# A transformer tower on eight cores: the first two groups' convolution sums placed in PSUM banks, bias products waited for at their first use, and a new order of steps

## The chip, the cores and the metric

The kernel runs on all 8 cores of one Trainium2 chip. Each core takes an eighth of the batch, and no core waits for another. The metric is device time in microseconds (us) of the slowest core. TensorE is called PE, VectorE DVE, ScalarE ACT, GpSimd POOL, and SyncE SP (it issues the DMAs here).

## The reference

128 images of 3x224x224 are cut into 196 patches each and go through one layer: patch embedding, a Mamba-2 block with a gate, and a mixture of a shared and three routed experts (two of them used per token).

```python
h = patches @ W.T + b + pos                        # 768 -> 192
# Mamba block on layernorm(h), itself normed again
zxbcdt = x_norm @ in_proj_w                        # z 384, x 384, B and C 64 each, dt 6
xBC = silu(causal_conv1d(xBC, conv_w, conv_b))     # 4 taps, along the tokens
dt = softplus(dt + dt_bias)
h_t = h_t-1 * exp(dt * A) + dt * x * B;  y = h_t . C   # per head; the kernel writes it as masked products
y = (y + x * D) * silu(z); y = y * rsqrt(mean(y*y)) * rms_w; y = y @ out_proj_w
h = h + x + (y * sigmoid(x_norm @ gate_w + gate_b)) @ out_w + out_b
# experts on layernorm(h)
h = h + shared(x) + sum_e w_e * expert_e(x)        # expert: silu(x @ gate) * (x @ up) @ down, 192 -> 384 -> 192
```

## The kernel before

A core works on 8 groups of two images (392 tokens). Products are done in float16, each operand split into a high and a low half; ACT makes the high halves, DVE or POOL the low ones. Every group passes some 110 steps, and a step issues its own work on each of the engines that take part in it. The written-out list SCHEDULE (PROLOGUE, then ORDER repeated for each round t, then EPILOGUE) gives one order of (step, group) pairs; each engine walks that list and issues its own share in that order, so an engine that waits holds up whatever it has behind. In a full round the front of group t, the scan of group t-1 and the experts of group t-2 are mixed.

The steps that matter here, with the lines of the kernel before:

- `biasa`, `bias`: PE multiplies the layer norm's bias with the projection weights (L1334, L1338) into the bank gate 0; DVE turns that into `pbias`, `dtbias`, `gbias` (L946 to L952) and signals `bias_ready`. DVE then waits for its own signal, and ACT waits for it at the end of its share of `bias`.
- `wproj`: ACT and DVE split the projection weights (L852, L854; L914, L917).
- `norm1`, `xn1`, `ta`, `tb`: moments on DVE, roots on POOL (L553, L555), shift on DVE (L1006), normed rows on ACT (L720), transposes on PE, split again (L651, L1018, L1021).
- `piece0` to `piece10`: expert weights, loaded into three buffers (`ft`, `fh`, `acc`) in turn; ACT makes the high half (L846), POOL the low one (L533), then SP loads the next piece into that buffer.
- `x0`, `x1`, `x2`, `bc`: projection on PE, ACT copies it with its bias to `xpad` (L689) and writes the first tap to `conv` (L694). `conv0` to `conv3`: DVE adds the other three taps in place (L1085), ACT takes the silu (L740, L748). `xpad` and `conv` are tensors in SBUF.
- `z0` to `z2`, `ga`, `gb`: the other projections; ACT reads them with their bias.
- `soft0` to `soft11`: softplus on small DVE instructions. `cum`, `cpart`: running sums of dt*A, transposed, copied by ACT to `cum_rows` (L702), stored to DRAM by SP and loaded back broadcast to all partitions (L467, L473). `cb0` to `cb5`: ACT takes the decays (L801, L802); `w0` to `w5`: DVE makes the weights (L1121); `y0` to `y2`: PE's scan products (L1537, L1540), which DVE finishes (L1134).
- `split`: high and low half of the patches (ACT L643, POOL L540). `embed0`, `embed1`: the embedding products.
- `f0` to `f12`, `h0` to `h11`, `d00` to `d31`: experts. Their results lie in the PSUM banks gate 0 and 1, up 0 and 1, and down, which nothing else uses but the bias products (gate 0) and 64 remaining rows of the embedding (up 0), both at the start.

All other products share three banks (`mix`), given out in turn along SCHEDULE: a product waits until what stood in its bank has been read.

Of the kernel before, what the change touches and what calls it, by code (L numbers as in the profile page):

```python
# [70 lines left out]
for name, width in (("ln_w", 2), ("ln_b", 2), ("rms_w", NI), ("conv_w", 4 * TAPS), ("conv_b", 4), ("D", NI), ("gate_b", 2),  # L71
# [17 lines left out]
    embed0 cb0 embed1 norm1 f0 cb1 g1 h0 g0 f1 xn1 w0 h1 xt3 w1 xt2 f2 comb0 cb2 h2 f3 xt0 cb3 h3 w2 ta comb1 tb  # L89
    comb2 w3 cb4 comb3 f4 cb5 f5 xt1 dt w4 h4 w5 d00 y0 y1 soft0 soft1 y2 h5 soft2 x0 f6 s0 s1 s2 comb4 comb5 conv0  # L90
    comb6 f7 d01 h6 comb7 x1 h7 comb8 soft3 x2 comb9 soft4 d10 f8 oa conv1 soft5 h8 gate gb ob f9 soft6 glow soft7
    d11 h9 conv2 soft8 ss soft9 ow0 h10 f10 f11 soft10 ow1 h11 norm2 soft11 ga f12 d20 split z0 cum xn2 d21 z1 d30
    cpart t2a t2b bc d31 store z2 base conv3 route keep
# [31 lines left out]
PROLOGUE = """
    embed0@0 scales@0 embed1@0 biasa@0 bias@0 norm1@0 wproj@0 piece0@0 piece1@0 xn1@0 piece2@0 ta@0 tb@0 dt@0
    piece3@0 piece4@0 soft0@0 piece5@0 soft1@0 x0@0 piece6@0 z0@0 soft2@0 z1@0 x1@0 soft3@0 split@1 x2@0 conv0@0
    soft4@0 z2@0 gb@0 soft5@0 soft6@0 piece7@0 bc@0 soft7@0 soft8@0 soft9@0 piece8@0 soft10@0 base@0 soft11@0
    conv1@0 cum@0 cpart@0 conv2@0 piece9@0 piece10@0 conv3@0 cb0@0 embed0@1 embed1@1 xt2@0 xt1@0 xt3@0 norm1@1 cb1@0
    g0@0 g1@0 ga@0 w0@0 xt0@0 xn1@1 cb2@0 cb3@0 w1@0 split@2 wout@0 w2@0 w3@0 cb4@0 y0@0 ta@1 tb@1 cb5@0 y1@0 w4@0  # L130
    x0@1 w5@0 s0@0 x1@1 s1@0 dt@1 y2@0 soft0@1 x2@1 soft1@1 s2@0 z0@1 z2@1 oa@0 conv0@1 soft2@1 conv1@1 ob@0 soft3@1
    gate@0 soft4@1 soft5@1 bc@1 glow@0 z1@1 soft6@1 soft7@1 ss@0 base@1 soft8@1 soft9@1 ow0@0 ow1@0 conv2@1 norm2@0
    soft10@1 embed0@2 soft11@1 gb@1 xn2@0 embed1@2 xt1@1 cum@1 cpart@1 norm1@2 t2a@0 xt0@1 t2b@0 xn1@2 ga@1 conv3@1
    xt2@1 xt3@1 f0@0 ta@2 tb@2 route@0 h0@0 comb0@0 f1@0 g1@1 g0@1 cb0@1 h1@0 cb1@1 dt@2 w0@1 w1@1 f2@0 cb2@1 h2@0
    w2@1 comb1@0 f3@0 y0@1 soft0@2 cb3@1 h3@0 f4@0 cb4@1 w3@1 soft1@2 cb5@1 d00@0 soft2@2 w4@1 x0@2 w5@1 x1@2
    soft3@2 s0@1 comb2@0 comb3@0 soft4@2 comb4@0 conv0@2 y1@1 h4@0 y2@1 f5@0 soft5@2 h5@0 d01@0 s1@1 soft6@2 z0@2
    s2@1 comb5@0 soft7@2 f6@0 f7@0 h6@0 x2@2 oa@1 soft8@2 conv1@2 h7@0 comb6@0 ob@1 bc@2 soft9@2 soft10@2 gate@1
    comb7@0 f8@0 glow@1 f9@0 h8@0 ss@1 soft11@2 comb8@0 comb9@0 keep@0 d10@0 split@3 ow0@1 h9@0 d11@0 ow1@1 h10@0
    f10@0 norm2@1 f11@0 h11@0 f12@0 d20@0 z2@2 cum@2 xn2@1 d21@0 z1@2 cpart@2 conv2@2 d30@0 t2a@1 store@0 t2b@1 gb@2
    d31@0 base@2 keep@1 ga@2 conv3@2 route@1  # L140
""".split()
EPILOGUE = """
    xt0@7 xt1@7 g1@7 comb0@6 f0@6 h0@6 g0@7 cb0@7 f1@6 w0@7 h1@6 cb1@7 xt3@7 f2@6 comb1@6 cb2@7 h2@6 w1@7 comb2@6
    xt2@7 comb3@6 cb3@7 w2@7 w3@7 f3@6 h3@6 comb4@6 cb4@7 w4@7 f4@6 y0@7 store@6 h4@6 y1@7 w5@7 h5@6 cb5@7 f5@6 s0@7
    d00@6 f6@6 y2@7 comb5@6 s1@7 d01@6 comb6@6 s2@7 f7@6 comb7@6 h6@6 comb8@6 comb9@6 d10@6 ob@7 h7@6 oa@7 gate@7
    f8@6 glow@7 ss@7 h8@6 ow0@7 ow1@7 norm2@7 f9@6 h9@6 d11@6 f10@6 xn2@7 h10@6 f11@6 d20@6 keep@7 t2a@7 t2b@7 h11@6
    d21@6 f0@7 h0@7 f12@6 f1@7 route@7 h1@7 d30@6 f2@7 h2@7 f3@7 h3@7 comb0@7 d31@6 comb1@7 f4@7 comb2@7 h4@7
    comb3@7 f5@7 h5@7 d00@7 comb4@7 comb5@7 h6@7 comb6@7 comb7@7 f6@7 h7@7 f7@7 comb8@7 d01@7 h8@7 f8@7 comb9@7
    d10@7 f9@7 h9@7 d11@7 f10@7 h10@7 d20@7 f11@7 f12@7 h11@7 d21@7 d30@7 d31@7 store@7
# [1617 lines left out]
```

## Time and profile before

| | |
|---|---|
| time, three runs | 513.67 us median (511.45 to 514.35) |
| profiled execution, slowest core (4) | span 514.6 us |
| spans of the cores | 506.9 to 514.6 us |
| PE busy | 463.2 us, 90% |
| DVE busy | 398.6 us, 77% |
| ACT busy | 381.9 us, 74% |
| POOL busy | 263.5 us, 51% |
| DMA | 29.96 MB, mean 58 GB/s |

The profile comes from one execution of its own. For it no time outside the trace is given; its own time is taken as the span of its slowest core, 514.6 us, which is 0.9 us above the median of the runs. The page cuts the span into 40 slices of 12.9 us and shows each engine's busy tenths in them; PE's row is 3755758899999999999999999999999998998995, and PEclk, the granted clock in tenths of full speed, 9758868989 in the first ten.

### The profile page before, as it was taken

The numbers are of one execution on the slowest core, as the hardware profiler recorded it, in microseconds if no ns is written. First come the engines' busy times: TensorE is split into PE (matmuls) and PEld (weight loads), VectorE is DVE, ScalarE is ACT, GpSimd is POOL, SyncE is SP. The second block draws the span as 40 slices with busy tenths as digits, with TensorE's granted clock in tenths as the row PEclk, the third lists the DMA queues.
The fourth block names the chain that finished last, engine by engine and source line by source line (L and its number), as shares of the span: only waits on it lengthen the run. The fifth ranks groups of instructions, "written<-read, shape, count | busy, mean of one in ns | idle before, by whom it ended". The sixth has DMA issues, their size and how long they took to land. (4 is left out here: it accounts for less than half of the span.)

```text
span 514.6 us, 11752 instructions; the slowest of 8 cores (506.9 to 514.6 us)
## 1 busy us (share of the span) xinstructions
PE 463.2 (90%) x4184; PEld 328.2 (64%) x4184; DVE 398.6 (77%) x1000; ACT 381.9 (74%) x836; POOL 263.5 (51%) x266
## 2 busy tenths in 40 slices
PE   3755758899999999999999999999999998998995
PEld 3732545756577766866786668676877674765564
DVE  4348978778887998599859986899789968864653
ACT  3159598588958986898699968996899768736531
POOL 4087756415773465436564656455644632752332
PEclk9758868989999999999999999999999999998999
DMA  7934522020006000330023001300120003000100
GB/s 223 296 97 117 112 86 93 3 97 1 1 3 211 2 2 1 96 117 3 1 99 115 3 1 64 149 1 2 34 87 2 3 1 119 2 2 2 53 1 29
DMA packets 11035, 29.96 MB, mean 58 GB/s; under 512 B 1648, under 2 KB 2736, under 8 KB 10976
## 3 DMA queue, kind: packets, MB, share of 16 engines
q1 hardware_dynamic: 10976, 29.20, 17.8%
q8 instruction: 34, 0.56, 0.5%
q14 instruction: 25, 0.20, 0.2%
HBM read 24.25 MB, written 2.48 MB: 52 GB/s over the span
## 5 line engine op out<-in xcount | busy, mean ns | idle before, releaser
L614 POOL TENSOR_TENSOR fh_lo<-fh,fh_hi 128x384 f16<-128x384 f32 (+1 forms) x96 | 92.5, 965 | 124.9 <-ACT fh_hi L835 124.8
L1085 DVE SCALAR_TENSOR_TENSOR conv<-xpad,cols,conv 128x392 f32<-128x392 f32 x96 | 78.2, 815 | 4.8 <-ACT conv L694 2.3
L1670 PE MATMUL down<-down_hi,fh_hi 128*128 128x192 f16 (+1 forms) x300 | 74.1, 247 | 5.2 <-DVE acc L1292 4.1
L1672 PE MATMUL down<-down_hi,fh_lo 128*128 128x192 f16 (+1 forms) x300 | 73.9, 246 | 0.0
L1671 PE MATMUL down<-down_lo,fh_hi 128*128 128x192 f16 (+1 forms) x300 | 73.9, 246 | 0.0
L835 ACT ACTIVATE fh_hi<-fh 128x384 f16<-128x384 f32 (+1 forms) x96 | 50.3, 524 | 11.5 <-DVE fh L1278 8.3
L1292 DVE SCALAR_TENSOR_TENSOR acc<-down,comb,acc 128x192 f32<-128x192 f32 (+1 forms) x75 | 28.8, 413 | 19.5 <-PE down L1672 18.6
L801 ACT ACTIVATE decay<-cum_all,ncum 98x196 f32<-98x196 f32 x96 | 43.0, 448 | 1.0 <-DVE wgt L1121 0.6
L828 ACT ACTIVATE ft<-gate 128x384 f32<-128x384 f32 (+1 forms) x56 | 27.5, 492 | 19.9 <-PE gate L1653 11.9
L1121 DVE SCALAR_TENSOR_TENSOR wgt<-decay,gm 98x588 f32<-98x588 f32 x48 | 38.5, 804 | 1.9 <-ACT decay L802 1.6
L540 POOL TENSOR_TENSOR pat_lo<-patches,pat_hi 128x1152 f16<-128x1152 f32 x14 | 33.3, 2401 | 8.8 <-ACT pat_hi L643 8.8
L1670 PEld LDWEIGHTS down<-down_hi,fh_hi 128*128 128x128 f16 (+1 forms) x300 | 29.5, 98 | 12.3 <-issue 6.1
L1278 DVE TENSOR_TENSOR fh<-ft,up 128x384 f32<-128x384 f32 (+1 forms) x56 | 31.0, 554 | 8.1 <-ACT ft L828 6.7
L802 ACT ACTIVATE decay<-cum_all,ncum 98x98 f32<-98x98 f32 x96 | 35.1, 365 | 0.0
L1645 PE MATMUL gate<-fa_hi,wga_hi 128*128 128x384 f16 (+1 forms) x96 | 32.5, 338 | 2.1 <-issue 1.6
L1647 PE MATMUL gate<-fa_lo,wga_hi 128*128 128x384 f16 (+1 forms) x96 | 32.1, 334 | 0.0
L1648 PE MATMUL gate<-fb_hl,wgb_hi 128*128 128x384 f16 (+1 forms) x96 | 32.0, 334 | 0.0
L1646 PE MATMUL gate<-fa_hi,wga_lo 128*128 128x384 f16 (+1 forms) x96 | 32.0, 334 | 0.0
L1646 PE MATMUL up<-fa_hi,wua_lo 128*128 128x384 f16 (+1 forms) x96 | 31.9, 332 | 0.0
L1647 PE MATMUL up<-fa_lo,wua_hi 128*128 128x384 f16 (+1 forms) x96 | 31.9, 332 | 0.0
L1645 PE MATMUL up<-fa_hi,wua_hi 128*128 128x384 f16 (+1 forms) x96 | 31.9, 332 | 0.0
L1648 PE MATMUL up<-fb_hl,wub_hi 128*128 128x384 f16 (+1 forms) x96 | 31.9, 332 | 0.0
(294 smaller groups left out, 1533.7 us busy)
## 6 DMA issues: line engine op xcount, KB each, us to landing
patches<-in_patches SPq DMA_DIRECT2D x14, 576.0 KB, 5.1
cum_all<-cum_scratch SPq DMA_DIRECT2D x24, 300.1 KB
out<-acc SPq DMA_DIRECT2D x8, 288.0 KB, 5.2
acc<-h SPq DMA_DIRECT2D x7, 288.0 KB, 2.5
patches<-in_patches SPq DMA_DIRECT2D x6, 192.0 KB, 6.8
cum_all<-in_w SPq DMA_DIRECT2D x2, 547.0 KB, 9.7
ft<-in_experts_gate SPq DMA_DIRECT2D x2, 384.0 KB, 3.2
fh<-in_experts_up SPq DMA_DIRECT2D x2, 384.0 KB, 3.2
```

The source lines that it names most:

```text
L614: gp.tensor_tensor(fh_lo[:, e % 2, k, c], fh[:, (t - 1) % 2, c], fh_hi[:, e % 2, k, c], ALU.subtract).then_inc(flo_ready.sem, 1)
L801: A(decay[:, h % 2, s, 0:TOKENS], cum_all[:, h, t0:t0 + TOKENS], ACT.Exp, bias=ncum[:, c:c + 1])
L835: A(fh_hi[:, e % 2, k, c], fh[:, (t - 1) % 2, c], ACT.Copy).then_inc(fhi_ready.sem, 1)
L1085: ins = V.scalar_tensor_tensor(out, xpad[:, k, :, tap:tap + TOKENS], col["conv_w"][:, TAPS * k + tap:TAPS * k + tap + 1], out, ALU.mult, A ...
L1121: V.scalar_tensor_tensor(wgt[:, h, :, :].rearrange("p s n -> p (s n)"), decay[:, h % 2, :, :].rearrange("p s n -> p (s n)"), 1.0, gm[:, :, ...
L1645: M(out[w], gua_hi[w][:, cols], fa_hi[:, c], start=not opens, stop=False, skip_group_check=True)
L1646: M(out[w], gua_lo[w][:, cols], fa_hi[:, c], start=False, stop=False, skip_group_check=True)
L1647: M(out[w], gua_hi[w][:, cols], fa_lo[:, c], start=False, stop=False, skip_group_check=True)
L1648: ins = M(out[w], gub_hi[w][:, cols], fb_hl[:, c], start=False, stop=opens, skip_group_check=True)
L1670: M(out, hi, down_hi[:, w], start=(k == 0), stop=False, skip_group_check=True)
L1671: M(out, hi, down_lo[:, w], start=False, stop=False, skip_group_check=True)
L1672: ins = M(out, lo, down_hi[:, w], start=False, stop=(k == NF - 1), skip_group_check=True)
```

## The change

1. `conv_of(g, k)`: for groups 0 and 1 (`PSUM_CONVS = 2`) the convolution's sums stand in PSUM, in gate 0, up 0, gate 1 and down for k = 0 to 3; from group 2 on in SBUF as before. ACT's first tap is written there, DVE's three taps read and write there, ACT's silu reads there. `xpad` stays in SBUF.
2. PE waits, in group 0's first two expert steps and first `down` step, until group 1's silus have read those banks.
3. The waits for `bias_ready` at the end of `bias` are gone from ACT and DVE; ACT waits for it where it first uses a bias, in `x`, `z`, `ga` and `gb` of group 0.
4. PROLOGUE, ORDER and EPILOGUE are rewritten. The pairs are the same, in another order. No instruction is added or taken away, the 30 table loads of ACT included; SP's queue holds the same DMAs in the same order.
5. `x_dt` waits for `dta_ready` in whichever `xt` step comes first.

```diff
+PSUM_CONVS = 2
-    embed0@0 scales@0 embed1@0 biasa@0 bias@0 norm1@0 wproj@0 piece0@0 piece1@0 xn1@0 piece2@0 ta@0 tb@0 dt@0
+    embed0@0 embed1@0 scales@0 wproj@0 norm1@0 biasa@0 bias@0 piece0@0 xn1@0 piece1@0 piece2@0 ta@0 tb@0 piece3@0 dt@0
...
+        conv_ps = gate_ps[0], up_ps[0], gate_ps[1], down_ps
+
+        def conv_of(g, k):
+            if g < PSUM_CONVS:
+                return conv_ps[k][:, 0:T].rearrange("p (s t) -> p s t", s=SEQS)
+            return conv[:, k, :, :]
...
+                if g == 0:
+                    act.wait_ge(bias_ready, 1)
...
-                A(conv[:, k, :, :], xpad[:, k, :, 0:TOKENS], ACT.Identity, bias=col["conv_b"][:, k:k + 1],
+                A(conv_of(g, k), xpad[:, k, :, 0:TOKENS], ACT.Identity, bias=col["conv_b"][:, k:k + 1],
...
-                act.wait_ge(bias_ready, 1)
...
-                dve.wait_ge(bias_ready, 1)
...
-                out = conv[:, k, :, :]
+                out = conv_of(g, k)
...
+                if g == 0 and t < 2:
+                    pe.wait_ge(silu_ready.sem, silu_ready.at(PSUM_CONVS - 1, t + 2))
...
+                if g == 0 and n == 0:
+                    pe.wait_ge(silu_ready.sem, silu_ready.at(PSUM_CONVS - 1, 4))
```

ACT's queue in the prologue, from the normed rows of group 0 (`rows`) to the patches of group 1 (`pat_hi`). Names are outputs and inputs: `down_hi`, `wga_hi`, `wgb_hi` are pieces, `xpad` and `conv` the projection x0, `zs` z0 and z1. Before:

```order
L846 ACTIVATE down_hi<-ft 128x768
L846 ACTIVATE down_hi<-fh 128x768
L720 ACTIVATE rows<-h,small,roots 128x192 x4
L846 ACTIVATE down_hi<-acc 128x768
L651 ACTIVATE xa_hi<-mix 128x392
L651 ACTIVATE xb_hl<-mix 64x392
L846 ACTIVATE wga_hi<-ft 128x768
L846 ACTIVATE wgb_hi<-fh 128x768
L790 ACTIVATE sp<-sp 98x24
L846 ACTIVATE wga_hi<-acc 128x768
L689 ACTIVATE xpad<-mix,pbias 128x2x196
L694 ACTIVATE conv<-xpad,cols 128x392
```

and now:

```order
L866 ACTIVATE down_hi<-ft 128x768
L736 ACTIVATE rows<-h,small,roots 128x192 x4
L866 ACTIVATE down_hi<-fh 128x768
L866 ACTIVATE down_hi<-acc 128x768
L665 ACTIVATE xa_hi<-mix 128x392
L665 ACTIVATE xb_hl<-mix 64x392
L866 ACTIVATE wga_hi<-ft 128x768
L810 ACTIVATE sp<-sp 98x24
L866 ACTIVATE wgb_hi<-fh 128x768
L705 ACTIVATE xpad<-mix,pbias 128x2x196
L710 ACTIVATE gate<-xpad,cols 128x392
L866 ACTIVATE wga_hi<-acc 128x768
```

The rows stand ahead of the second piece, x0 stands ahead of the sixth (`wga_hi<-acc`), and its first tap goes to the bank gate.

DVE's queue from the first convolution of group 0 to its last. Before:

```order
L1085 SCALAR_TENSOR_TENSOR conv<-xpad,cols,conv 128x392 x3
L1052 TENSOR_SCALAR sp<-sp 98x24
L1054 SCALAR_TENSOR_TENSOR sp<-sp 98x24 x4
L1056 SCALAR_TENSOR_TENSOR sp<-sp 98x24
L1060 SCALAR_TENSOR_TENSOR dth<-sp 98x24
L1012 SCALAR_TENSOR_TENSOR small<-small,roots 128x4
L1063 TENSOR_TENSOR dta<-dth,aneg 98x24
L1085 SCALAR_TENSOR_TENSOR conv<-xpad,cols,conv 128x392 x3
L1075 TENSOR_SCALAR ncum<-mix 98x4x6
L1085 SCALAR_TENSOR_TENSOR conv<-xpad,cols,conv 128x392 x6
```

and now:

```order
L1102 SCALAR_TENSOR_TENSOR gate<-xpad,cols,gate 128x392 x3
L1071 SCALAR_TENSOR_TENSOR sp<-sp 98x24 x4
L1073 SCALAR_TENSOR_TENSOR sp<-sp 98x24
L1077 SCALAR_TENSOR_TENSOR dth<-sp 98x24
L1080 TENSOR_TENSOR dta<-dth,aneg 98x24
L1092 TENSOR_SCALAR ncum<-mix 98x4x6
L1029 SCALAR_TENSOR_TENSOR small<-small,roots 128x4
L1102 SCALAR_TENSOR_TENSOR up<-xpad,cols,up 128x392 x3
L1102 SCALAR_TENSOR_TENSOR gate<-xpad,cols,gate 128x392 x3
L1102 SCALAR_TENSOR_TENSOR down<-xpad,cols,down 128x392 x3
```

The running sums (`ncum`) now stand ahead of the second convolution, and the convolutions' third operand and output are banks.

ACT's queue in the prologue where patches (`pat_hi`) and group 1's normed activations (`xa_hi`, `xb_hl`) are split, among group 0's decays. Before:

```order
L643 ACTIVATE pat_hi<-patches 128x1152 x2
L801 ACTIVATE decay<-cum_all,ncum 98x196
L802 ACTIVATE decay<-cum_all,ncum 98x98
L801 ACTIVATE decay<-cum_all,ncum 98x196
L802 ACTIVATE decay<-cum_all,ncum 98x98
L651 ACTIVATE xa_hi<-mix 128x392
L651 ACTIVATE xb_hl<-mix 64x392
```

and now:

```order
L657 ACTIVATE pat_hi<-patches 128x1152 x2
L665 ACTIVATE xa_hi<-mix 128x392
L665 ACTIVATE xb_hl<-mix 64x392
L821 ACTIVATE decay<-cum_all,ncum 98x196
L822 ACTIVATE decay<-cum_all,ncum 98x98
```

The split of group 1's normed activations (`xa_hi`, `xb_hl`) now stands ahead of the fifth head's decays.

## Rows read from the trace of the kernel before

**Rows 1.** Spans and granted clock of a fast core and the slowest.
```profile
core 0: 507.6 us, clock 0.949
core 4: 514.6 us, clock 0.950
```

**Rows 2.** Busy: PE, PEld, DVE, ACT, POOL; clock, DMA share, GB/s; in the prologue.
```profile
20.00:30.00 10.00, 3.09 (x18) 2.99 (x17) 5.18 (x18) 5.11 (x8) 3.88 (x4) 0.50 0.47 151
...
40.00:50.00 10.00, 6.32 (x34) 2.88 (x34) 8.99 (x15) 9.90 (x15) 6.66 (x4) 0.83 0.46 119
```

**Rows 3.** PE's largest wait, 16 to 135 us: total, times, longest.
```profile
PE mix L1434 <- ACT rows L720: 7.5, 1, 7.5
```

**Rows 4.** The view of rows 2, a stretch of full rounds.
```profile
160.00:210.00 50.00, 48.95 (x457) 35.00 (x456) 43.37 (x114) 42.03 (x95) 28.35 (x29) 1.00 0.10 32
```

**Rows 5.** PE's largest wait, 160 to 460 us.
```profile
PE down L1670 <- DVE acc L1292: 3.3, 5, 0.8
```

**Rows 6.** By time, core 4: start, duration, engine, line, instruction, [idle before].
```profile
16.93 0.35 DVE L974 TENSOR_TENSOR h<-up,xs 64x192 f32<-64x192 f32 x1 [0.89 <-PE up L1397]
...
23.94 1.14 DVE L980 BATCH_NORM_STATS2 stats<-h 128x6 f32<-128x192 f32 x4
23.94 1.21 ACT L852 ACTIVATE w1a_hi<-cum_all,lnw_scaled 128x1094 f16<-128x1094 f32 x1 [9.81 <-DVE gbias L952]
...
26.04 2.13 POOL L553 TENSOR_TENSOR roots<-roots_in,power 128x4 f32<-128x4 f32 x1 [10.94 <-DVE roots_in L1001]
...
27.21 1.34 DVE L917 SCALAR_TENSOR_TENSOR w1b_lo<-cum_all,lnw_scaled,w1b_hi 64x1094 f16<-64x1094 f32 x1
...
28.66 1.86 ACT L720 ACTIVATE rows<-h,small,roots 128x192 f32<-128x192 f32 x4 [0.95 <-DVE small L1006]
```

**Rows 7.** Two DVE lines over the whole run: minimum/median/maximum ns.
```profile
L1085 DVE SCALAR_TENSOR_TENSOR conv<-xpad,cols,conv x96: 614/627/2621, 40.7 to 427.1; 128x392 f32<-128x392 f32 x96
...
L1134 DVE SCALAR_TENSOR_TENSOR y<-xs,dskip,mix x24: 522/615/623, 72.4 to 447.0; 128x392 f32<-128x392 f32 x24
```

**Rows 8.** Convolutions, 36 to 60 and 80 to 108 us: busy, mean ns, idle.
```profile
L1085 DVE SCALAR_TENSOR_TENSOR conv<-xpad,cols,conv 128x392 f32<-128x392 f32 x12 | 16.9, 1416 | 1.4 <-ACT conv L694 1.2
...
L1085 DVE SCALAR_TENSOR_TENSOR conv<-xpad,cols,conv 128x392 f32<-128x392 f32 x12 | 8.5, 710 | 0.3
```

**Rows 9.** By time, core 4: three convolutions and POOL's subtractions beside them.
```profile
45.66 5.92 DVE L1085 SCALAR_TENSOR_TENSOR conv<-xpad,cols,conv 128x392 f32<-128x392 f32 x3
...
46.08 5.09 POOL L540 TENSOR_TENSOR pat_lo<-patches,pat_hi 128x1152 f16<-128x1152 f32 x2 [3.03 <-ACT pat_hi L643]
```

**Rows 10.** By time, core 4: the fifth piece's load, its high half, x0, residual's norm.
```profile
33.04 0.33 SPq L480 DMA_DIRECT2D fh<-in_experts_gate  x1
...
36.57 0.84 ACT L846 ACTIVATE wgb_hi<-fh 128x768 f16<-128x768 f32 x1 [1.24 <-DMA fh<-in_experts_gate]
...
39.23 0.57 ACT L689 ACTIVATE xpad<-mix,pbias 128x392 f32<-128x392 f32 x1
...
52.02 1.84 ACT L711 ACTIVATE base<-h,small,root 128x192 f32<-128x192 f32 x4
```

**Rows 11.** By time, core 4: the running sums' store, the decays' table load.
```profile
54.44 0.38 SPq L467 DMA_DIRECT2D cum_scratch<-cum_rows  x1
...
63.24 1.28 ACT L801 ACT_TABLE_LOAD   x1 [2.29 <-DMA cum_all<-cum_scratch]
```

**Rows 12.** The same on core 0.
```profile
52.77 0.38 SPq L467 DMA_DIRECT2D cum_scratch<-cum_rows  x1
...
59.22 1.28 ACT L801 ACT_TABLE_LOAD   x1
```

**Rows 13.** By time, core 4: fifth head's decays, group 1's split, its first projection.
```profile
73.37 0.45 ACT L801 ACTIVATE decay<-cum_all,ncum 98x196 f32<-98x196 f32 x1
...
74.60 0.48 ACT L651 ACTIVATE xa_hi<-mix 128x392 f16<-128x392 f32 x1
...
76.33 0.51 PE L1371 MATMUL mix<-xa_hi,w1a_hi 128*128 128x392 f16 x1 [0.91 <-DVE xb_hl L1021]
```

More of the change, by code:

```diff
@@ L88 @@
 ORDER = """
[L89 to L93, printed above, removed]
+    embed0 cb0 embed1 norm1 f0 g1 h0 cb1 g0 f1 xn1 xt3 h1 w0 w1 xt2 f2 comb0 h2 xt0 cb2 f3 comb1 h3 w2 ta comb2 tb cb3
+    comb3 w3 f4 cb4 cb5 f5 xt1 dt h4 w4 w5 d00 y0 y1 y2 soft0 h5 soft1 x0 comb4 f6 soft2 comb5 s0 s1 s2 conv0 comb6 f7
+    d01 comb7 soft3 h6 comb8 x1 soft4 comb9 h7 x2 d10 f8 soft5 oa conv1 soft6 d11 gate gb ob h8 f9 glow soft7 conv2 ss
+    soft8 h9 soft9 ow0 soft10 h10 ow1 f10 f11 ga soft11 h11 norm2 d20 f12 cum split z0 xn2 d21 cpart z1 d30 t2a t2b
+    store bc d31 z2 base conv3 keep route
 """.split()
@@ L131 @@
[L131 to L140, printed above, removed]
+    embed0@0 embed1@0 scales@0 wproj@0 norm1@0 biasa@0 bias@0 piece0@0 xn1@0 piece1@0 piece2@0 ta@0 tb@0 piece3@0 dt@0
@@ new lines @@
+    soft0@0 piece4@0 soft1@0 soft2@0 x0@0 piece5@0 z0@0 piece6@0 split@1 x1@0 x2@0 soft3@0 z1@0 soft4@0 conv0@0 z2@0
+    soft5@0 piece7@0 soft6@0 piece8@0 soft7@0 soft8@0 soft9@0 soft10@0 soft11@0 cum@0 bc@0 cpart@0 base@0 conv1@0
+    conv2@0 piece9@0 ga@0 conv3@0 piece10@0 embed0@1 xt2@0 embed1@1 cb0@0 cb1@0 g0@0 norm1@1 g1@0 xt1@0 cb2@0 xt3@0
+    cb3@0 xt0@0 w0@0 gb@0 xn1@1 w1@0 wout@0 split@2 w2@0 w3@0 y0@0 ta@1 tb@1 cb4@0 cb5@0 y1@0 x0@1 w4@0 x1@1 w5@0 s0@0
+    dt@1 y2@0 s1@0 soft0@1 soft1@1 x2@1 s2@0 z0@1 z2@1 oa@0 soft2@1 conv0@1 conv1@1 soft3@1 soft4@1 soft5@1 ob@0
@@ L141 @@
+    f7@0 x2@2 comb7@0 oa@1 h6@0 comb8@0 soft6@2 conv1@2 h7@0 soft7@2 soft8@2 bc@2 f8@0 comb9@0 ob@1 soft9@2 soft10@2
+    gate@1 f9@0 h8@0 glow@1 ss@1 h9@0 soft11@2 split@3 d10@0 ow0@1 ow1@1 d11@0 h10@0 f10@0 norm2@1 f11@0 h11@0 d20@0
+    f12@0 z2@2 xn2@1 cum@2 d21@0 cpart@2 z1@2 conv2@2 d30@0 t2a@1 store@0 t2b@1 keep@1 gb@2 d31@0 ga@2 base@2 conv3@2
+    route@1
 """.split()
 EPILOGUE = """
-    xt0@7 xt1@7 g1@7 comb0@6 f0@6 h0@6 g0@7 cb0@7 f1@6 w0@7 h1@6 cb1@7 xt3@7 f2@6 comb1@6 cb2@7 h2@6 w1@7 comb2@6
@@ L144 @@
[L144 to L148, printed above, removed]
@@ L149 @@
-    d10@7 f9@7 h9@7 d11@7 f10@7 h10@7 d20@7 f11@7 f12@7 h11@7 d21@7 d30@7 d31@7 store@7
+    xt0@7 xt1@7 g1@7 f0@6 g0@7 h0@6 w0@7 cb0@7 f1@6 store@6 h1@6 cb1@7 w1@7 comb0@6 f2@6 cb2@7 comb1@6 h2@6 xt3@7
+    xt2@7 comb2@6 w2@7 comb3@6 cb3@7 w3@7 f3@6 h3@6 cb4@7 f4@6 comb4@6 y0@7 cb5@7 h4@6 y1@7 w4@7 w5@7 h5@6 f5@6 s0@7
+    d00@6 f6@6 y2@7 comb5@6 d01@6 s1@7 comb6@6 comb7@6 comb8@6 s2@7 f7@6 h6@6 comb9@6 d10@6 ob@7 oa@7 gate@7 h7@6 f8@6
+    glow@7 ss@7 ow0@7 h8@6 ow1@7 f9@6 norm2@7 h9@6 f10@6 h10@6 d11@6 xn2@7 f11@6 h11@6 d20@6 keep@7 t2a@7 t2b@7 d21@6
@@ L150 @@
+    f0@7 h0@7 f12@6 f1@7 route@7 d30@6 h1@7 comb0@7 f2@7 h2@7 f3@7 d31@6 h3@7 f4@7 h4@7 comb1@7 f5@7 comb2@7 h5@7
+    comb3@7 d00@7 h6@7 comb4@7 store@7 comb5@7 comb6@7 f6@7 comb7@7 h7@7 f7@7 comb8@7 d01@7 comb9@7 h8@7 f8@7 d10@7
+    f9@7 h9@7 d11@7 f10@7 h10@7 d20@7 f11@7 f12@7 h11@7 d21@7 d30@7 d31@7
 """.split()
@@ L165, with earliest @@
     TURN_IN_BANK[unit] = n // MIX_BANKS + 1
+def earliest(g, *units):
+    return next(step for step, group in SCHEDULE if group == g and step in units)
 def latest(g, *units, before=None):
```

19 lines of the change are left out of this document (12 added, 7 removed).

## The prediction

> **What bounds the kernel now.** I read the cores first, then the busy time by stretch, then PE's waits, then the prologue instruction by instruction. The spans differ by 7 us between core 0 and core 4 [rows 1], and the slowest sets the time. By stretch there are two regimes. In full rounds PE is busy for 48.95 of 50 us at full clock [rows 4]: it is the bound there, and its products do not change. Over 160 to 460 us its largest wait is 3.3 us in five pieces, for one bank that DVE empties [rows 5]. In the prologue PE is busy for 3.09 and 6.32 us of two stretches of 10 [rows 2], with the clock at 0.50 (its lower level, 1.2 GHz) in the first; its longest wait there is one of 7.5 us for the normed rows [rows 3]. So the end moves by what the prologue's chain moves, and the question is how much earlier group 1's projections begin, at 76.33 us on core 4 [rows 13]. From there on PE has work nearly all the time.
>
> **The start: the bias wait, and the weights ahead of the norm.** ACT sat for 9.81 us until the biases were done before it split the projection weights, and DVE's moments began only at 23.94 too, behind the biases [rows 6]. Now ACT needs only the scale, and DVE makes that right behind the remaining rows' `h`, which ends at 17.3 (16.93 + 0.35); so w1a_hi runs from 17.5, and w1b_hi behind it until 19.9. DVE's two low halves (1.34 each) end at 21.5. The moments take what they took, 2.1 us from 23.94 to POOL's root at 26.04, so now until 23.6. The root takes 2.1, and the biases lie beside it. With the shift the rows begin at 26.0 instead of 28.66 [rows 6]: **2.6 us earlier**. Of the two parts neither works alone: without the wait but in the old order the DVE chain would still stand behind the biases.
>
> **Up to the first convolution.** In before x0 is read at 39.23, behind the fourth, fifth and sixth pieces of expert weights [rows 10]. Now only the fourth and fifth stand ahead of it. x0's product is no bound: by the rows it would be there at about 34. The fifth's load is: it is asked for when POOL has the low half of the second piece, which follows the root by 7.0 us (26.04 to 33.04) in before, and as much now, for POOL has the same work between; so at 23.6 + 7.0 = 30.6. ACT began its high half 3.5 us after the asking (33.04 to 36.57), now at 34.1, and is through at 34.9. So x0 is read at 34.9 instead of 39.23, and DVE's first tap, which followed that by 1.4, starts at 36.3 instead of 40.7 [rows 7, 10]: **4.3 us earlier**.
>
> **ACT up to the running sums.** From 39.23 to 52.02 ACT works without a gap (9.90 of 10 us busy from 40 to 50 [rows 2]): 12.8 us [rows 10]. After it come the residual's norm (1.84), a silu and `cum_rows`, whose store is issued at 54.44 [rows 11]. In the new order gb and the norm come after the running sums, the sixth piece (0.84, the duration of the fifth) falls in between: 34.9 + 12.8 + 0.84 - 0.4 (gb) + 0.3 (`cum_rows`) gives a store at 48.4: **6.0 us earlier**. DVE is not in the way: the running sums (`ncum`) now stand ahead of the second convolution.
>
> **The convolutions.** The line has a minimum of 614 ns and a maximum of 2621 [rows 7]. Group 0's twelve took 16.9 us, mean 1416 ns, group 1's 8.5 us, mean 710 [rows 8]. Beside POOL's two long subtractions three of them took 5.92 us [rows 9], three at the median would take 1.9. Both of their tensor inputs lie in SBUF. No row has a DVE instruction that writes to PSUM; the nearest is `y`, of the same size with one input from PSUM, which never took over 623 ns in 24 times, POOL busy or not [rows 7]. Bounds: 0.6 us each if nothing else costs, 1.2 if the bank is paid for twice, as input and as output. I take 0.63, nearest to `y`: 12 x 0.63 = 7.6, so DVE gains 16.9 - 7.6 = **9.3 us** in group 0 and about 1 in group 1. This gain is not on the path a second time; it is what lets the terms around it arrive: DVE's last tap then follows ACT's first tap of `bc` at about 50, and sets nothing. At 1.2 us each the nine last ones take 10.8 us from about 44.5 and end at 55.3, and the decays slip by 3 to 4.
>
> The Trainium skill ("VectorE: DVE Perf Modes", section on the TRN2 errata) speaks against this part: it gives VectorE a fixed cost of 58 cycles with a source in SBUF and 120 with one in PSUM. The rows say otherwise here (614 and 522 ns at least, 627 and 615 in the median). By the page the twelve would cost 12 x 62 cycles, an estimate of 0.8 us more, and the time would be 507.3 if all of it lay on the path.
>
> **The round trip, and what is late next.** The running sums are stored and loaded back: 8.8 us from issue to the decays' table load on core 4, of which ACT waited for the last 2.3; at most 6.5 on core 0, where nothing waited [rows 11, 12]. With 8.8 the table load comes at 57.2 instead of 63.24: still **6.0 us earlier**. ACT is then free, for after 48.4 it has some 6.5 us of work. With 6.5 the bound would be ACT at 55, and 2 us more would be won; I take 8.8, for the slowest core sets the time. DVE must have masks and xdt for the first weights, which I put at about 59, 1 us ahead of the weights at 59.9 by the table load: three things (round trip, ACT, DVE) stand close together.
>
> **From the decays to group 1's projections.** From the table load at 63.24 to `xa_hi` at 74.60 it is 11.4 us [rows 11, 13]. Now the fifth head's decays (73.37 to 74.60, 1.2 us) stand behind `xa_hi`, and gb's second half is the shorter one (0.16). So `xa_hi` at 57.2 + 11.4 - 1.4 = 67.2, the first projection 1.7 behind it, at 68.9 to 69.1 instead of 76.33: **7.2 us**.
>
> **The rest.** In full rounds the order changes on all queues, but PE has 1 us in 50 to give, and the wait for the bank `down` sits behind the same DVE instructions as before. I cost it at nothing, hidden by PE's own work; bounds are a gain of 3.3 us over the five waits and a loss of the same size. PE's new waits for the silus cost nothing: transposes that need the same silus stand ahead of f0, and the B-C products ahead of d00. The end's chain of the last two down steps has the same order. Nothing.
>
> Sum, against the profiled execution: 514.6 - 7.2 = 507.4; that execution is 0.9 us above the median of the runs, so **506.5 us**.
>
> **The rivals.**
>
> *The round trip takes the gain.* The store is earlier, so it meets the loads of pieces. For it: the share of the DMA engines is 0.46 from 40 to 50 us [rows 2], where the store now is. Against it: on core 0 it took at most 6.5 [rows 12]. If it takes 12 us instead of 8.8, the gain is 4.0 and the time is 509.7.
>
> *PE keeps its clock.* With the gaps shorter, the stretch at 0.50 [rows 2] could go; 3.09 us of products in such a stretch would take half. Two such stretches and what follows faster from them: another 3 to 4 us, 503. Against it: up to 55 us PE has as many gaps as before.
>
> *The bank does not free DVE.* Either the writes cost as much as above or POOL still holds them up; then 509.7 to 510.5. The Trainium skill ("SBUF — State Buffer", Who interferes with whom) says that an instruction with two SBUF inputs contends with GpSimd's reads and one with at most one does not; by that rule this rival falls, and `y`'s 24 times agree.
>
> *Slower: the rounds pay.* y0, y1 and y2 now stand together, straight behind the last weights, so PE could wait for w5 in each of six rounds. It decides at 7.2 / 6 = 1.2 us a round; at 1.7 the time is 506.5 + 10.2 = 516.7. For it: w5 is the last of the weights that DVE makes. Against it: DVE has 6.6 us in 50 free [rows 4], and w5 was one step away before, too.
>
> **How the numbers follow.** The forecast's own case (503.5 to 509) 0.60; the round trip 0.17; the clock 0.12; the bank 0.05; slower 0.03; a smaller mishap that leaves it within 0.5% (2.6 us, about what a measurement of this kernel can tell) 0.03. Faster: the first four but for the tail of two of them, 0.90; same 0.06; slower 0.04. The range must leave out no more than 2 in 10: 502 to 510.5, which takes in the clock's 503, the round trip's 509.7 and the bank's.
>
> **What would show it.** ACT's rows of group 0 at 26 us; the first convolution at 36; L1102 never over 0.7 us in groups 0 and 1, twelve in 7.6 us; the store of the running sums at 48.4; the decays' table load at 55 to 57 on all cores; group 1's first projection at 69; PE's busy share in full rounds unchanged. Wrong would be: taps of 1 us or more, a round trip over 10, or more than 1.2 us of new waits a round.

## The result, and the profile after

The changed kernel takes 507.13 us in the median of five runs; the kernel before, beside it, 514.35 (511.45 to 517.26). One of the five, at 568.67 us, ran with one die at a lower clock; such executions are left out of the ratios and of all medians below, and without it the median is 507.04. The ratio of the runs is 0.9842, with a 95% interval of 0.9806 to 0.9878: 8.1 us, and clear of no change. A later set of five runs of the same kernel gave 505.98 us and 0.981 (0.9784 to 0.9837), so the gain is 8 to 10 us.

The cores first, as in [rows 1]. The slowest is now core 7, and its profiled execution is the 507.48 us run:

```profile
core 4: 504.0 us, clock 0.956
...
core 7: 505.8 us, clock 0.955
```

All later rows of this kernel are of core 7 unless said otherwise. The spread over the cores fell from 7.7 to 6.2 us. A run's time is some 1.7 us more than the span of its slowest core (507.48 for 505.8). Then the prologue in order of time; it answers to [rows 6, 10, 11, 13] (start, duration, engine, line, instruction, idle before it and what ended that):

```profile
17.47 0.35 DVE L991 TENSOR_TENSOR h<-up,xs 64x192 f32<-64x192 f32 x1 [1.15 <-PE up L1414]
...
18.06 1.21 ACT L872 ACTIVATE w1a_hi<-cum_all,lnw_scaled 128x1094 f16<-128x1094 f32 x1 [3.48 <-DVE lnw_scaled L921]
...
23.99 1.03 POOL L567 TENSOR_TENSOR roots<-roots_in,power 128x4 f32<-128x4 f32 x1 [8.36 <-DVE roots_in L1018]
...
25.25 1.86 ACT L736 ACTIVATE rows<-h,small,roots 128x192 f32<-128x192 f32 x4
...
34.00 0.57 ACT L705 ACTIVATE xpad<-mix,pbias 128x392 f32<-128x392 f32 x1
...
35.40 1.96 DVE L1102 SCALAR_TENSOR_TENSOR gate<-xpad,cols,gate 128x392 f32<-128x392 f32 x3 [1.05 <-ACT gate L710]
...
47.34 0.33 SPq L494 DMA_DIRECT2D fh<-in_experts_up  x1
...
47.71 0.50 SPq L481 DMA_DIRECT2D cum_scratch<-cum_rows  x1
...
50.82 1.25 SPq L487 DMA_DIRECT2D cum_all<-cum_scratch  x3
...
57.03 1.28 ACT L821 ACT_TABLE_LOAD   x1 [3.60 <-DMA cum_all<-cum_scratch]
...
67.13 0.48 ACT L665 ACTIVATE xa_hi<-mix 128x392 f16<-128x392 f32 x1
...
69.23 0.51 PE L1388 MATMUL mix<-xa_hi,w1a_hi 128*128 128x392 f16 x1
```

The reader is to see the shift grow along the chain: 3.4 us at the rows of group 0 (25.25, was 28.66), 5.2 at x0, 6.7 at the store, 6.2 at the decays' table load, 7.1 at group 1's first projection (against core 4 of before). In the mean of the eight cores the same moments are 2.8 us (rows), 4.9 (x0), 6.3 (store) and 6.0 (table load) earlier. The wait for the running sums has grown, from 2.3 to 3.6 us.

The convolutions, by the bank they stand in, over the whole run (count, minimum/median/maximum in ns, first and last start); they answer to [rows 7, 8]:

```profile
L1102 DVE SCALAR_TENSOR_TENSOR conv<-xpad,cols,conv x72: 612/627/1164, 117.7 to 417.5; 128x392 f32<-128x392 f32 x72
L1102 DVE SCALAR_TENSOR_TENSOR gate<-xpad,cols,gate x12: 618/631/631, 35.4 to 87.7; 128x392 f32<-128x392 f32 x12
L1102 DVE SCALAR_TENSOR_TENSOR up<-xpad,cols,up x6: 616/631/631, 45.4 to 79.3; 128x392 f32<-128x392 f32 x6
L1102 DVE SCALAR_TENSOR_TENSOR down<-xpad,cols,down x6: 625/630/631, 49.1 to 97.4; 128x392 f32<-128x392 f32 x6
```

In a bank none of 24 took over 631 ns, with POOL at work beside many of them. A bank as an input and the output at once costs 4 ns in the median against the median of the same sum in SBUF. The 72 left in SBUF still reach 1164.

A stretch of full rounds, as in [rows 4] (PE, PEld, DVE, ACT, POOL busy, granted clock, DMA share, GB/s), shows PE as the bound as before, at full clock:

```profile
160.00:210.00 50.00, 49.74 (x487) 36.49 (x487) 43.34 (x113) 43.07 (x96) 26.61 (x26) 1.00 0.07 26
```

To separate prologue and rest I take from every core's trace the moment at which ACT splits group 1's normed activations (`xa_hi`), and what is left of the span after it. Over the eight cores the mean of the moment went from 72.88 to 65.58 us, **7.3 us earlier**; the mean of the rest was 436.6 and is 436.5. So the whole gain in the mean span lies ahead of that moment. The profiled executions also differ in when they get going: the rows of group 0 began at 25.0 in the mean here and at 25.1 and 25.7 in two others with the same prologue (e0 and e6 below), whose split came at 65.7 and 66.0. A difference of half a microsecond in these means shows nothing.

### The profile page after: what moved, and what is told of

It reads as the page before. It is cut to its first block, busy times and chain, and to the rows that moved or that the text cites. A ratio compares the mean times of both kernels' runs of the same rounds, so it can differ in the third digit from the quotient of the medians.

```text
span 505.8 us, 11760 instructions; the slowest of 8 cores (499.6 to 505.8 us)
## 1 busy us (share of the span) xinstructions
PE 462.8 (91%) x4184; PEld 327.6 (65%) x4184; DVE 397.9 (79%) x1000; ACT 382.1 (76%) x836; POOL 257.3 (51%) x266
## 4 chain that ended last, share of the span: by engine, by line
PE 69%; DVE 10%; ACT 7%; issue 5%; DMA 4%; POOL 3%; SPq 1%; POOLq 0%; DVEq 0%; ACTq 0%
PE down L1691 5%; PE down L1693 4%; PE down L1692 4%; PE gate L1664 4%; PE mix L1554 4%; PE mix L1577 3%; PE mix L1427 3%; PE gate L1667 3%; PE gate L1665 3%; PE gate L1666 3%; PE up L1667 3%; PE up L1664 3%; PE up L1666 3%; PE up L1665 3%; PE gate L1672 2%
## 5 line engine op out<-in xcount | busy, mean ns | idle before, releaser
L1102 DVE SCALAR_TENSOR_TENSOR conv<-xpad,cols,conv 128x392 f32<-128x392 f32 x72 | 46.0, 639 | 2.8 <-ACT conv L710 1.1
L1554 PE MATMUL mix<-wgt,xdt 98*64 98x196 f32 x192 | 26.5, 355 | 6.4 <-DVE wgt L1138 5.3
## 6 DMA issues: line engine op xcount, KB each, us to landing
cum_all<-in_w SPq DMA_DIRECT2D x2, 547.0 KB, 10.1
```

What stands on the lines that cost most here:

```text
L1102: ins = V.scalar_tensor_tensor(out, xpad[:, k, :, tap:tap + TOKENS], col["conv_w"][:, TAPS * k + tap:TAPS * k + tap + 1], out, ALU.mult, A ...
L1554: M(mix(u, g)[rows, t0:t0 + TOKENS], xdt[:, 2 * s, cols], wgt[:, head, s, 0:TOKENS], start=(s == 0), stop=False, skip_group_check=True)
```

## The experiments

Each row rests on 4 to 11 executions; "us" is their median. The columns on the right are means over the eight cores of the profiled execution: the decays' table load, group 1's split, the rest of the span behind it. "Before" ran beside each set of runs, and each ratio is to the one beside it.

| kernel | us | ratio to before (95%) | table | split | rest |
|---|---|---|---|---|---|
| before | 514.35 | | 61.2 | 72.9 | 436.6 |
| changed | 507.04 | 0.9842 (0.9806 to 0.9878) | 55.2 | 65.6 | 436.5 |
| changed, again | 505.98 | 0.9810 (0.9784 to 0.9837) | 55.3 | 65.7 | 436.1 |
| e1 sums in SBUF | 513.07 | 0.9943 (0.9918 to 0.9968) | 58.9 | 70.3 | 437.9 |
| e2 wait alone | 516.46 | 0.9986 (0.9960 to 1.0012) | 62.5 | 74.1 | 437.0 |
| e3 banks alone | 513.17 | 0.9925 (0.9900 to 0.9951) | 60.5 | 72.0 | 436.1 |
| e4 wait back | 506.83 | 0.9825 (0.9797 to 0.9853) | 55.1 | 65.4 | 436.6 |
| e5 old start | 507.38 | 0.9848 (0.9821 to 0.9875) | 57.7 | 68.1 | 436.1 |
| e6 old rounds | 506.75 | 0.9813 (0.9780 to 0.9845) | 55.8 | 66.0 | 436.1 |
| e7 copy of sums earlier | 507.40 | 0.9816 (0.9785 to 0.9847) | 56.8 | 67.1 | 436.8 |
| e9 store first | 507.99 | 0.9862 (0.9839 to 0.9884) | 56.6 | 67.3 | 436.1 |
| e10 and masks | 507.45 | 0.9860 (0.9840 to 0.9879) | 56.8 | 67.3 | 436.6 |
| e11 SBUF, softplus first | 511.93 | 0.9936 (0.9916 to 0.9957) | 58.9 | 71.4 | 438.6 |
| e12 and piece late | 506.48 | 0.9826 (0.9798 to 0.9855) | 52.6 | 65.9 | 436.3 |

### The mark

> The changed kernel once more, as the mark for the other three. All theories: 507 us (506.5 to 507.5), the decays' table load of group 0 between 53 and 58 us on all cores, with ACT waiting for the running sums.

It gave 505.98 us, a little below the expected span; the table loads lay between 52.95 and 57.43, with 0.6 to 3.6 us of waiting for the running sums on every core.

### e1: new order, sums in SBUF

```diff
-PSUM_CONVS = 2
+PSUM_CONVS = 0
```

PE's waits for the silus go with it.

> The changed kernel with PSUM_CONVS = 0: new order, new start, but all convolution sums in SBUF. Theory A (the gain is ACT's earlier start and shorter chain; the banks only let it arrive): group 0's first three taps stay near 1.9 us, the nine others take 9 to 12 us instead of 5.9, the last ends at 54 to 57 instead of 51.1, and with it the masks and the first weights come 0 to 3 us later; time 508 to 510. Theory B (DVE's 9.3 us are the gain): nearly all of it goes, 513 to 514.5.

Measured: 513.07 us. Of the 8 to 10 us only 3 are left, as theory B says. Theory A fails in the taps too: the first three take 3.2 to 3.6 us on every core and not 1.9, the nine others 8.5 on seven cores and 9.8 on one. Core 4 of this kernel, in order of time:

```profile
37.73 3.44 DVE L1102 SCALAR_TENSOR_TENSOR conv<-xpad,cols,conv 128x392 f32<-128x392 f32 x3 [1.24 <-ACT conv L710]
...
43.09 4.74 POOL L554 TENSOR_TENSOR pat_lo<-patches,pat_hi 128x1152 f16<-128x1152 f32 x2
...
43.31 2.24 DVE L1073 SCALAR_TENSOR_TENSOR sp<-sp 98x24 f32<-98x24 f32 x1
...
45.59 2.29 DVE L1077 SCALAR_TENSOR_TENSOR dth<-sp 98x24 f32<-98x24 f32 x1
...
47.91 0.18 DVE L1080 TENSOR_TENSOR dta<-dth,aneg 98x24 f32<-98x24 f32 x1
48.15 0.52 PE L1506 MATMUL mix<-dta,upper 98*98 98x24 f32 x2 [2.39 <-DVE dta L1080]
...
49.02 0.20 DVE L1092 TENSOR_SCALAR ncum<-mix 98x24 f32<-98x24 f32 x1 [0.93 <-PE mix L1507]
...
49.62 8.51 DVE L1102 SCALAR_TENSOR_TENSOR conv<-xpad,cols,conv 128x392 f32<-128x392 f32 x9
...
50.66 0.59 ACT L705 ACTIVATE xpad<-mix,pbias 128x392 f32<-128x392 f32 x1 [2.04 <-PE mix L1392]
...
56.30 0.53 ACT L756 ACTIVATE xs<-conv 128x392 f32<-128x392 f32 x1 [1.99 <-DVE conv L1102]
...
60.54 1.28 ACT L821 ACT_TABLE_LOAD   x1
```

The first three taps take 3.44 us for 1.96, and the softplus behind them comes just late enough to meet POOL's subtraction of the patches. Two instructions that take 0.18 us elsewhere take 2.24 and 2.29, each ending as one of POOL's two does. So the running sums come at 49.0 on this core (44.6 on the same core with the banks, but this execution's rows had begun 2.4 us later there); in the mean of the eight cores they are 3.6 us later, and the rows only 0.4.

The lines show how that reaches ACT. In PE's queue `bc`'s projection stands behind the products of the running sums, and those wait for the softplus (0.7 to 4.8 us, on every core); so ACT waits for the projection, 2.6 us in the mean. Then it waits 2.3 us more for the taps, which start late and run long, and behind the table load 1.3 us for weights. In the changed kernel none of the three waits is over 0.3 us in the mean. The store comes later as well, but its round trip does not end last: no core of e1 waits for the running sums. On the eight cores the store is 2.9 us later in the mean, the table load 3.7, the split 4.7; the rest is 1.4 longer, where group 1's taps are in SBUF too.

### e11: the same, softplus ahead of x0's taps

```diff
-    soft4@0 conv0@0 z2@0 soft5@0 piece7@0 soft6@0 piece8@0 soft7@0 ... soft11@0 cum@0
+    soft4@0 soft5@0 ... soft11@0 conv0@0 z2@0 piece7@0 piece8@0 cum@0
```

> The kernel with the new order and the sums in SBUF, with group 0's softplus and dta ahead of x0's taps on DVE. Theory F (that kernel is slow for its first taps, 3.4 us instead of 2.0, push three or four small softplus instructions beside POOL's long subtraction, where each takes 2.2 us, so that the running sums come at 47 to 49 instead of 44): running sums again at 44 to 45, store at 48, masks 59 to 60, time 509.5 to 511.5. Rival (only the nine later taps count): 512.5 to 514, as with the taps first.

Measured: 511.93 us, between the two theories; its ratio, 0.9936, is that of e1 (0.9943) within the intervals, so nothing is gained. The running sums come back to 42.8 to 46.4 on all cores and the store is 1.0 us earlier in the mean, as theory F says; but now x0's taps meet the long subtraction (the twelve take 13 to 15 us for 12 to 13), ACT waits 3.7 to 4.1 us for taps on every core, and the table load stays at 58.9. (The split is 1.1 us later, but the rows of this profiled execution, the slowest of its six, had begun 0.8 later.) So the small instructions are one way in which the contention reaches the path, and the taps are another; neither of these two orders avoids both.

### e3: the banks alone

The kernel before with `conv_of` and PE's two waits, and nothing else.

> The kernel before with only the convolution sums of groups 0 and 1 in the banks. Theory A: group 0's twelve convolutions take 7.8 us instead of 16.9, but ACT stores the running sums at 53 to 55 us as before, so the decays of the slowest cores, which wait for the round trip, begin at 61 to 63 as before; 512 to 514, a gain under 1.5. Theory B (DVE's time is the gain): 506 to 509.

Measured: 513.17 us, 0.9925 (0.9900 to 0.9951): a gain of 2.5 to 5 us by the ratio, more than theory A's 1.5. The kernel before gave 517.35 us beside this set and 514.35 to 515.63 beside the others, so in absolute times it is nearer 1 to 2. Core 2, which waits longest:

```profile
51.85 1.96 DVE L1095 SCALAR_TENSOR_TENSOR down<-xpad,cols,down 128x392 f32<-128x392 f32 x3
...
54.52 0.38 SPq L477 DMA_DIRECT2D cum_scratch<-cum_rows  x1
...
62.23 1.28 ACT L811 ACT_TABLE_LOAD   x1 [4.26 <-DMA cum_all<-cum_scratch]
```

DVE has ended the last tap 5 us earlier than before, and ACT, which in the kernel before waited 3.4 us in the mean for the convolutions, no longer does. But the store is where it was (mean 54.3, before 53.7), and ACT spends what it has won on waiting for the running sums: 2.0 to 4.3 us on all cores, where before five cores waited not at all. This is theory A's mechanism. In the mean the split moves by 0.9 us. e1 and e3 leave out one part each and keep 2.6 and 0.9 us at the split; together the parts give 7.3. Neither alone is worth much because each leaves another chain to end last: with the banks alone the running sums, with the order alone the softplus and the taps.

### e2 and e4: the wait for the biases

e2 is the kernel before with the waits moved; e4 the changed kernel with them back:

```diff
                 A(aneg[:, :], col["A_log"][0:H, :], ACT.Exp).then_inc(aneg_exp, 1)
+                act.wait_ge(bias_ready, 1)
```

(and the same on DVE at the end of its biases).

> The kernel before with only the waits for the biases moved to their first use. Theory A: ACT splits the projection weights at 15 to 17.5 us, but DVE's low halves, moments and shift still stand behind the biases, so the rows of group 0 begin within 0.3 us of where they did: time of the kernel before, 513 to 515. Rival (the wait alone was what cost): the rows 3 us earlier and 510 to 511.5.

> The changed kernel with the two waits for the biases back at the end of the step bias. Theory A says that with the projection weights split ahead of it in the order the wait ends at about 24.6 us, where ACT waits for a load until 24.4 anyway: 507 to 507.3, no difference. The rival, that the step and the wait work only together (as the prediction put it): ACT is held before the first piece and the rows, some us are lost, 508.5 to 510.5.

e2: 0.9986 (0.9960 to 1.0012), no difference. ACT splits the weights at 16.6 us on core 4 and the rows still begin at 28.07. e4: 506.83 us, no difference either. On core 4 of e4 ACT's queue reads

```profile
17.11 1.21 ACT L872 ACTIVATE w1a_hi<-cum_all,lnw_scaled 128x1094 f16<-128x1094 f32 x1 [3.49 <-DVE lnw_scaled L922]
...
24.03 0.84 ACT L866 ACTIVATE down_hi<-ft 128x768 f16<-128x768 f32 x1 [4.52 <-DMA ft<-in_down]
```

The weights now stand ahead of the wait in the order, and behind it ACT has nothing until the first piece has landed: on this core the biases are done at 23.65, 0.4 us ahead of the piece. Edit 3 is worth nothing by itself and nothing beside the new order; the 9.81 us wait of [rows 6] was removed by `wproj` being moved.

### e5: the old start

```diff
-    embed0@0 embed1@0 scales@0 wproj@0 norm1@0 biasa@0 bias@0 piece0@0 xn1@0 piece1@0 piece2@0
+    embed0@0 scales@0 embed1@0 biasa@0 bias@0 norm1@0 wproj@0 piece0@0 piece1@0 xn1@0 piece2@0
```

> The changed kernel with the first eleven pairs in the old order (scales, biases, norm, projection weights), but without the waits. Theory A: DVE's moments stand behind the biases again, the rows of group 0 begin at 28 to 28.7 instead of 25.2, and the whole chain up to group 1's projections follows: 3 to 3.4 us lost, 510 to 510.5. Rival: slack at the loads of the pieces or at the round trip swallows it, 507 to 508.

Measured: 507.38 us, 0.3 to 1.4 us more than the changed kernel. The mean split moves by 2.5 us, 65.6 to 68.1, the latest by 2.4 (69.97 for 67.59), and on five cores the rows begin at 28.2 to 28.7 as expected. The spans agree: averaged over the eight cores and the executions, they are 504.2 us here and 502.1 and 501.9 in the two sets of the changed kernel, 2.1 to 2.4 less. The slowest core alone, which sets the time, shows only about one of it, within the uncertainty. In the profiled executions that is because the late cores of e5 have a short rest behind the split (435.4 to 435.7 us) and the slowest of the changed kernel a long one (438.7); why the rest differs between cores stays open. Core 7 of e5 shows why the rows are later:

```profile
23.91 1.14 DVE L997 BATCH_NORM_STATS2 stats<-h 128x6 f32<-128x192 f32 x4
...
25.91 1.35 DVE L932 SCALAR_TENSOR_TENSOR w1a_lo<-cum_all,lnw_scaled,w1a_hi 128x1094 f16<-128x1094 f32 x1
26.01 2.13 POOL L567 TENSOR_TENSOR roots<-roots_in,power 128x4 f32<-128x4 f32 x1 [10.10 <-DVE roots_in L1018]
...
28.63 1.86 ACT L736 ACTIVATE rows<-h,small,roots 128x192 f32<-128x192 f32 x4 [1.60 <-DVE small L1023]
```

POOL's root takes 2.13 us beside DVE's long subtractions and 1.03 without them: the contention works in both directions.

### e6: the old rounds

The changed kernel with ORDER and EPILOGUE of before, PROLOGUE of after.

> The changed kernel with ORDER and EPILOGUE of before and the new PROLOGUE. Theory A: PE bounds the full rounds in either order, 506.5 to 507.7. Rival C (the rounds' new order pays a part): 508.5 to 511.

Measured: 506.75 us; the rest of the span is 436.1 in the mean, against 436.5. The new order of the rounds neither gives nor costs anything that this can show. No run takes back the middle of the new prologue alone (x0 ahead of the sixth piece, gb and the residual's norm behind the running sums, the split ahead of the fifth head's decays); what that is worth is read from the chain of moments and not shown by itself.

### e7, e9, e10, e12: what is late now

Every core of the changed kernel waits for the running sums, 1.0 to 3.6 us, so the obvious next step is an earlier store. e7 puts `cpart@0` ahead of `piece8@0` and `bc@0`:

```diff
-    soft5@0 piece7@0 soft6@0 piece8@0 soft7@0 ... soft11@0 cum@0 bc@0 cpart@0 base@0 conv1@0
+    soft5@0 piece7@0 soft6@0 soft7@0 ... soft11@0 cum@0 cpart@0 piece8@0 bc@0 base@0 conv1@0
```

> The changed kernel with cpart of group 0 ahead of its eighth piece and of bc, so that ACT copies the running sums at about 45.5 instead of 47.4. If the round trip is what the decays wait for (1 to 3.6 us on all cores), the store is issued 1.9 earlier, the table load comes 1 to 1.9 earlier and the time is 505 to 506. Rival: the trip takes so much longer beside the loads, or the masks on DVE are late, 507.

Measured: 507.40 us, no gain. Core 7, first ACT and then SP's queue:

```profile
45.99 0.23 ACT L718 ACTIVATE cum_rows<-mix 24x98 f32<-24x98 f32 x1
...
47.92 0.33 SPq L494 DMA_DIRECT2D fh<-in_experts_up  x1
...
48.29 0.49 SPq L481 DMA_DIRECT2D cum_scratch<-cum_rows  x1
...
51.64 1.26 SPq L487 DMA_DIRECT2D cum_all<-cum_scratch  x3
```

The copy is done at 46.2, but in SP's queue the store stands behind the load that step `piece7` issues (that of the eleventh piece), and this one waits for POOL. The expectation went by ACT's queue alone. And the load back is asked for 3.4 us after the store, as in the changed kernel (2.9 to 3.4 on all cores), where in the kernel before it was 1.9 to 2.5 with the same load 1.3 us ahead:

```profile
53.12 0.33 SPq L480 DMA_DIRECT2D fh<-in_experts_up  x1
...
56.47 1.19 SPq L473 DMA_DIRECT2D cum_all<-cum_scratch  x3
```

e9 puts `cum@0 cpart@0` ahead of `piece7@0`, so that nothing stands between:

> The changed kernel with cum and cpart of group 0 ahead of its seventh piece, so that the store of the running sums stands ahead of the last 384 KB load in SP's queue, not 0.4 us behind it. Theory D (the store waits for its place in the queue, and its leg of the trip, 1.9 to 2.0 us in the kernel before and 2.9 to 3.4 now, is long because of the load ahead of it): store at 45.5 instead of 46.6 to 48.4, loading back asked 2 us behind it, decays' table load at 53 to 54.5 on all cores, where ACT is free, and no longer up to 57.5; first weights at 57 to 57.8, bound by the masks; 503.5 to 505. Rival E (the trip is long for what other cores transfer): table load still up to 57, 506 to 507.5.

Core 7 of e9, SP's queue and then ACT's:

```profile
45.35 0.37 SPq L481 DMA_DIRECT2D cum_scratch<-cum_rows  x1
46.94 1.26 SPq L487 DMA_DIRECT2D cum_all<-cum_scratch  x3
48.25 0.41 SPq L494 DMA_DIRECT2D fh<-in_experts_up  x1
```

```profile
52.77 0.67 ACT L764 ACTIVATE cs<-down 64x196 f32<-64x196 f32 x2
57.75 0.84 ACT L866 ACTIVATE wub_hi<-fh 128x768 f16<-128x768 f32 x1 [4.31 <-DMA fh<-in_experts_up]
58.61 1.28 ACT L821 ACT_TABLE_LOAD   x1
```

Theory D's first half holds: without the 384 KB ahead of it the store's leg is 1.6 us on this core (1.3 on core 0), and the running sums are asked back 3.9 us earlier. The Trainium skill ("DMA: Bandwidth & Descriptors", on queues, rings and completion order) says that each DMA engine takes the descriptors of one ring in order; the traces agree (2.9 to 3.4 us with the load 0.4 us ahead, 1.9 to 2.5 with it 1.3 ahead, 1.3 and 1.6 with none). But the load that was passed is now the late one: it stands behind 900 KB of running sums, lands 9.5 us after its issue, and ACT, which has this last piece ahead of the decays, waits 4.3 us for it. Time 507.99, a little slower than the changed kernel.

e10 adds the masks ahead of group 1's moments (`g0@0 g1@0 norm1@1`), and e12, on top of that, moves `piece10@0` from ahead of `embed0@1` to behind `gb@0`, with a wait of POOL for its own root:

> The kernel of the run before with both masks ahead of group 1's moments on DVE. If the masks bound the first weights there, they come up to 1 us earlier: 502.8 to 504.3. If the decays do, no difference: 503.5 to 505.

> The kernel with the store first and the masks together, and the eleventh piece, whose load now lands 9 to 10 us after its issue, moved on ACT from ahead of the decays to behind eight of them (POOL's low half waits for its root there). If that piece alone held the decays at 54.8 to 59.4: table load at 53 to 55 on all cores, straight behind the B and C silus, first weights 3 us behind it, group 1's split at 64 to 66 instead of 65.7 to 69.5; 503.5 to 505.5. If the sums' load back is itself late beside the patches: table load up to 57, ACT waiting for it, 506 to 507.5.

e10 gave 507.45 us; its masks are through 1.4 us earlier in the mean and nothing follows, for the same piece still holds the decays (the second of the two cases). e12 shows it: the table load lies at 51.8 to 53.5 on all eight cores, directly behind the C silu, and no core waits for the running sums. Yet the time is 506.48. Core 0 of e12:

```profile
53.53 1.28 ACT L823 ACT_TABLE_LOAD   x1
...
57.25 1.48 DVE L1127 TENSOR_TENSOR xdt<-mix,dth 98x384 f32<-98x384 f32 x3
...
58.65 0.76 DVE L1140 SCALAR_TENSOR_TENSOR wgt<-decay,gm 98x588 f32<-98x588 f32 x1
...
59.51 0.46 ACT L823 ACTIVATE decay<-cum_all,ncum 98x196 f32<-98x196 f32 x1 [2.11 <-DVE wgt L1140]
```

The first decays have been ready since 56.2, but DVE has moments and three xdt ahead of the first weights; those come 5.1 us behind the table load, not 2.7, and then ACT waits 2.1 us for DVE. The split is at 65.9 in the mean, as in the changed kernel. What differs is the spread: in its profiled execution the splits of the cores lie within 1.7 us (64.9 to 66.6), against 3.5 in the changed kernel. No version here beats the changed kernel beyond the uncertainty.

## Why the prediction was right, and where it was not

The predicted time, 506.5 us, was within 0.6 of both medians, and the forecast that the whole gain lies ahead of group 1's projections held: 7.3 us in the mean there, nothing behind it, for 7.2 forecast. That the time itself was hit so closely is in part luck. The sum is in effect 513.67 - 7.2 (the 0.9 us between profile and runs, which sets a span beside a time, drops out), and the kernel before gave 514.35 and 515.10 beside the two sets of the changed kernel; by the ratios the gain is 8.1 and 9.8 us, so the forecast of it was low by 0.9 and 2.6. Step by step:

- **Start.** 2.6 us were forecast at the rows and 3.4 came on the slowest core, 2.8 in the mean. The mis-sized term is POOL's root: 2.13 us were carried over from [rows 6], and 1.03 were taken, since DVE's long subtractions no longer lie beside it. It began 0.4 us later than forecast (23.99 for 23.6). In the trace of before group 1's root takes 1.02, which I passed over.
- **"Of the two parts neither works alone."** Half of this is wrong. The waits moved without the order give nothing (e2), as said. But the order without the moved waits gives all (e4). I had not asked where the wait would stand in the new order, and what ACT would have to do behind it.
- **Up to the first convolution, and ACT's chain.** x0 at 34.0 for 34.9, the first tap at 35.4 for 36.3, the store at 47.7 for 48.4: the earlier root, handed on. On core 4 x0 was as early, but ACT's chain from there to the store took 14.4 us, for 13.7 on core 7 and 13.5 forecast, so the store came at 48.37. The load of the fifth piece as the bound of x0 is right.
- **The convolutions.** 0.63 us each, as forecast; 7.8 us from the first to the last of the twelve, gaps between groups left out, for 7.6. No sum in a bank was held up. The Trainium skill ("SBUF — State Buffer", Who interferes with whom) says that a VectorE instruction with two inputs in SBUF contends with GpSimd's reads and that one with at most one does not, outside the modes in which it reads through both of its SBUF ports. For these sums the runs agree: with two inputs in SBUF twelve of them took 11.5 to 18.8 us, with one 7.8. The 0.8 us more that the prediction estimated from the Trainium skill ("VectorE: DVE Perf Modes", the TRN2 errata) did not come: the sums in the banks take 631 ns in the median for 627.
- **What the banks are worth.** The term that failed. With the banks DVE's last tap ends at about 51 and sets nothing, as forecast; but what it would cost to lack them was put at 3 to 4 us if each sum cost 1.2. e1, in which they cost 1.0 in the mean, lost 4.7 us at the split and 6 to 7 in time. I had followed only the last taps (ACT waits 2.3 us for them there); the contention also reaches the softplus, through which the running sums come 3.6 us later and `bc`'s projection with them (2.6 us of ACT's waiting). "DVE is not in the way" of the store was true only with the banks.
- **Round trip.** Table load at 57.0 on core 7 and 57.5 on core 4, for 57.2. Right in size (9.1 and 9.3 us for 8.8, from a store that came earlier on core 7), with a change inside that I had not foreseen: the store's leg is 1 us longer, for it now stands 0.4 us behind a load, where it stood 1.3 us behind it. What is late next (trip, ACT, DVE within about a microsecond) is what e9 to e12 found, one behind the other.
- **Decays to projections.** 10.1 us from table load to split, for 10.0; projection at 69.2 for 68.9 to 69.1.
- **The rounds and the end.** Nothing, shown by e6 and by the rest of the span.
- **The rivals.** The trip did not take 12 us (9.3 at most); PE did not keep its clock (a granted clock of 0.51 from 20 to 30 us, 0.50 before); the bank freed DVE; the rounds are no slower. None came true, though the trip is what all cores wait for.

## What to carry to other kernels

Two parts that shorten chains of nearly equal length must be judged together: e1 and e3 keep 2.6 and 0.9 us of 7.3. When a step is moved, follow it in every queue that it issues to, and ask what the transfer that it passes will then be late for. And where DVE and POOL meet in SBUF, look not at the big instructions alone but at small ones on the path: for the big ones a bank of PSUM that stands idle was a cheap way out here.
